# Window attention and a routed feed-forward on one core: the logit bias of the maxima moved from TensorE to ScalarE, and one TensorE signal per feed-forward chunk

### What is the reference?

```python
# attention: 16 heads of 8; windows of 64 tokens, every 32 tokens, and the last window once more
q, k, v = (split_heads(x @ w + b) for w, b in ((Wq, bq), (Wk, bk), (Wv, bv)))
scores = einsum("bhnqd,bhnkd->bhnqk", qw, kw) / sqrt(8) + pos_bias[None, :, None]   # pos_bias: 16 x 64 x 64
ow = einsum("bhnqk,bhnkd->bhnqd", softmax(scores), vw)
merged = (overlapping windows summed) / counts
x = layernorm(x + merged @ Wo + bo)
# feed-forward: 8 experts, hidden 256, the two best of each token
vals, idx = top_k(x @ router_w.T, 2)
g = sigmoid(vals); g = g / g.sum()
x = layernorm(x + sum over e of g_e * ((silu(x @ w_gate[e]) * (x @ w_up[e])) @ w_down[e]))
```

### What was edited?

ScalarE copies the float32 bias into each of the two PSUM banks of `score_ps`, as soon as VectorE has taken the maximum of that bank; the maximum is taken by single banks, and TensorE waits per bank. Its four bias matmuls for the maxima go; a set of matmuls at the start writes both tiles once. The bias of the transposed logits stays on TensorE. In the feed-forward TensorE signals once per chunk (`chunk_ps`), after the turn of the tokens; the order within a chunk becomes down (of two chunks before), gate and up, turn, and the turned tokens always use one bank. `x1t_sb` shares the memory of `ctxt_sb`.

```diff
-                def bias_s(k, v, ps=score_ps, behind=0):
-                    after(pe, max_done, NU * k + v - behind)
-                    for n in range(2):
-                        for a in range(2):
-                            rows = slice(64 * a, 64 * a + 64)
-                            pe.matmul(ps[rows, n, :], fold[:, rows], bias_hl[:, 0, n * 512:n * 512 + 512],
-                                      start=True, stop=False, skip_group_check=True)
...
+                def seed_s(k, v, ps=score_ps, behind=0):
+                    for n in range(2):
+                        after(act, max_done, 2 * (NU * k + v - behind) - 1 + n)
+                        act.copy(ps[:, n, :], bias_f[:, n * 512:n * 512 + 512]).then_inc(seeded, 1)
...
                         if u == 2 and there(i + 1):
                             v_copy(i + 1, 1 - par, 0)
+                        if u < NU - 1 and there(i + 1):
+                            seed_s(i + 1, u + 1)
+                        if u == NU - 1 and there(i + 2):
+                            seed_s(i + 2, 0)
                         if u == 3 and not first:
                             x1_copy(i - 1, 1 - par)
...
                 def maximum(k, par, v, ps=score_ps):
-                    dve.wait_ge(s_ready, NU * k + v + 1)
-                    dve.tensor_reduce(neg_max[:, par, v, :], ps[:, :, :].rearrange("p b (h k) -> p (b h) k", k=W),
-                                      AX_X, ALU.max, negate=True).then_inc(max_done, 1)
+                    for n in range(2):
+                        dve.wait_ge(s_ready, 2 * (NU * k + v) + n + 1)
+                        dve.tensor_reduce(neg_max[:, par, v, 8 * n:8 * n + 8], ps[:, n, :].rearrange("p (h k) -> p h k", k=W),
+                                          AX_X, ALU.max, negate=True).then_inc(max_done, 1)
...
                 def scores(k, par, v, ps=score_ps):
...
-                    products(ps, par, v, 0, 1).then_inc(s_ready, 1)
+                    for n in range(2):
+                        pe.wait_ge(seeded, 2 * (NU * k + v) + n + 1)
+                        products(ps, par, v, 0, 1, n).then_inc(s_ready, 1)
...
                 def silu(s):
-                    act.wait_ge(gate_ps, s + 1)
+                    act.wait_ge(chunk_ps, s + 1)
...
                 def scale(s):
-                    dve.wait_ge(y_ps, s + 1)
+                    dve.wait_ge(chunk_ps, s + 1 + LATE)
...
-                for s in range(SLOT_CHUNKS):
+                for s in range(SLOT_CHUNKS + LATE):
...
-                    gate_up(s)
+                    if s >= LATE:
+                        last = down(s - LATE, e_of[s - LATE])
+                    if s < SLOT_CHUNKS:
+                        last = gate_up(s)
...
                     if s + 2 < SLOT_CHUNKS:
-                        turn(s + 2)
-                    if s:
-                        down(s - 1, e_before)
-                down(SLOT_CHUNKS - 1, e_of)
+                        last = turn(s + 2)
+                    last.then_inc(chunk_ps, 1)
```

More of the change, by code:

```diff
@@ L111, in build @@
         b_o = sb("b_o", [P, P])
-        bias_hl = sb("bias_hl", [P, 2, 1024], F16)
+        bias_f = sb("bias_f", [P, 1024])
+        bias_hl = sb("bias_hl", [P, 1024], F16)
         wgu_sb = sb("wgu_sb", [P, E, 2, 2 * HID])
@@ L147, in build @@
         res = sb("res", [P, TT, P])
+        x1t_sb = ctxt_sb
         stats = sb("stats", [P, TT, 6])
@@ L155, in build @@
         euler = sb("euler", [P, TOP * TT])
-        x1t_sb = sb("x1t_sb", [P, TOK])
         logit, top = sb("logit", [P, TT, E]), sb("top", [P, TT, E])
@@ L209, in build @@
         ident_made, v_cleared = sem("ident_made"), sem("v_cleared")
-        bias_in = sem("bias_in")
+        bias_in, bias_f_in = sem("bias_in"), sem("bias_f_in")
         made = sem("made")
@@ L229, in build @@
         s_ready, max_done = sem("s_ready"), sem("max_done")
+        written, seeded = sem("written"), sem("seeded")
         maxt_ps, maxt_ready, rows_in = sem("maxt_ps"), sem("maxt_ready"), sem("rows_in")
@@ L242, in build @@
         fill_made, tables_begun = sem("fill_made"), sem("tables_begun")
-        gate_ps, up_ps, silu_done, h_done = sem("gate_ps"), sem("up_ps"), sem("silu_done"), sem("h_done")
-        y_ps, scaled, result_out = sem("y_ps"), sem("scaled"), [sem(f"result_out{n}") for n in range(RBUF)]
+        chunk_ps, silu_done, h_done = sem("chunk_ps"), sem("silu_done"), sem("h_done")
+        scaled, result_out = sem("scaled"), [sem(f"result_out{n}") for n in range(RBUF)]
         final_in = [sem(f"final_in{n}") for n in range(AHEAD)]
@@ L286, in table_value @@
             return eng.value_load(table[0:1, s:s + 1], min_val=0, max_val=largest)
-        def turned_ps(s):
-            return bank[1 if s < 2 * HT * HBUF or s % 2 else 0][:, 0:HALF]
         with nc.Block() as block:
@@ L313, in _ @@
                 sp.dma_start(rw_sb[:, :], rw_t).then_inc(rw_in, 16)
-                for n, src in ((0, bias), (1, bias_t)):
-                    for rows in (0, 64):
-                        sp.dma_start(prob[rows:rows + 64, n, :], src).then_inc(bias_in, 16)
+                for rows in (0, 64):
+                    sp.dma_start(prob[rows:rows + 64, 1, :], bias_t).then_inc(bias_in, 16)
+                for rows in (0, 64):
+                    sp.dma_start(bias_f[rows:rows + 64, :], bias).then_inc(bias_f_in, 16)
                 def halves_out(k, par):
@@ L349, in stacks_s @@
                 def stacks_s(k, par):
-                    after(sp, s_ready, NU * (k - 1))
+                    after(sp, s_ready, 2 * NU * (k - 1))
                     settle(sp)
@@ L661, in ctx_copy @@
                     act.wait_ge(ctx_done, NU * (k + 1))
+                    after(act, logit_ps, k)
                     after(act, wo_ps, k)
                     act.activation(ctxt_sb[:, :], ctx_ps[:, :], ACT.Identity, bias=b_v[:, :], scale=1.0).then_inc(ctxt_ready, 1)
+                def seed_s(k, v, ps=score_ps, behind=0):
+                    for n in range(2):
+                        after(act, max_done, 2 * (NU * k + v - behind) - 1 + n)
+                        act.copy(ps[:, n, :], bias_f[:, n * 512:n * 512 + 512]).then_inc(seeded, 1)
                 def step(i, par, first, last):
@@ L701, in weights_in @@
                 def weights_in(s, e):
-                    after(act, up_ps, s + 1 - WBUF)
+                    after(act, chunk_ps, s + 1 - WBUF)
                     settle(act)
@@ L707, in high @@
                 def high(s):
-                    act.wait_ge(xt2_ps, s + 1)
-                    after(act, up_ps, s + 1 - HBUF)
+                    if s < 2:
+                        act.wait_ge(xt2_ps, s + 1)
+                    else:
+                        act.wait_ge(chunk_ps, s - 1)
                     settle(act)
-                    act.copy(x_hi[:, s % HBUF, :], turned_ps(s)).then_inc(x_high, 1)
+                    act.copy(x_hi[:, s % HBUF, :], bank[1][:, 0:HALF]).then_inc(x_high, 1)
                 def silu(s):
-                    act.wait_ge(gate_ps, s + 1)
+                    act.wait_ge(chunk_ps, s + 1)
                     after(act, h_done, s - 1)
@@ L721, in _ @@
                     qk_copy(k)
+                act.wait_ge(bias_f_in, 32)
+                act.wait_ge(written, 1)
+                for v in range(2):
+                    seed_s(0, v, (score_ps, scoret_ps)[v], 1)
                 act.wait_ge(consts_in, 16 * N_CONST)
@@ L726, in _ @@
                 v_copy(0, 0, 1)
+                for v in range(2, NU):
+                    seed_s(0, v, (score_ps, scoret_ps)[v % 2], 1)
+                seed_s(1, 0)
                 all_steps(act, step)
@@ L749, in _ @@
                                0.0).then_inc(cleared, 1)
-                dve.wait_ge(bias_in, 64)
-                dve.tensor_copy(bias_hl[:, :, :], prob[:, :, :]).then_inc(dve_made, 1)
+                dve.wait_ge(bias_in, 32)
+                dve.tensor_copy(bias_hl[:, :], prob[:, 1, :]).then_inc(dve_made, 1)
                 dve.wait_ge(dve_made, 1)
-                dve.tensor_tensor(bias_hl[64:128, :, :], prob[64:128, :, :], bias_hl[64:128, :, :],
+                dve.tensor_tensor(bias_hl[64:128, :], prob[64:128, 1, :], bias_hl[64:128, :],
                                   ALU.subtract).then_inc(dve_made, 1)
@@ L1007, in low @@
                     dve.wait_ge(x_high, s + 1)
-                    after(dve, up_ps, s + 1 - HBUF)
                     settle(dve)
-                    dve.tensor_tensor(x_lo[:, s % HBUF, :], turned_ps(s), x_hi[:, s % HBUF, :].bitcast(F32),
+                    dve.tensor_tensor(x_lo[:, s % HBUF, :], bank[1][:, 0:HALF], x_hi[:, s % HBUF, :].bitcast(F32),
                                       ALU.subtract).then_inc(x_low, 1)
@@ L1014, in hidden @@
                     dve.wait_ge(silu_done, s + 1)
-                    dve.wait_ge(up_ps, s + 1)
-                    after(dve, y_ps, s + 1 - HBUF)
+                    dve.wait_ge(chunk_ps, s + 1)
```

(53 more changed lines are left out.)

### What does the profiler show before the change?

One profiled execution on the slowest core, in us unless ns is written; L12 is line 12 of the kernel. 1 busy time (PEld: TensorE's weight loads), 2 busy tenths in 40 slices (PEclk: granted clock), 3 DMA queues, 4 the chain that ended last, 5 costly groups with the idle time before them and its releaser, 6 DMA issues. The chain is left out here.

```text
span 805.4 us, 33669 instructions
## 1 busy us (share of the span) xinstructions
PE 679.9 (84%) x13562; PEld 553.4 (69%) x13562; DVE 514.3 (64%) x1623; ACT 371.9 (46%) x546; POOL 431.0 (54%) x483
## 2 busy tenths in 40 slices
PE   4499998999979889898898998977999999999100
PEld 2266767767767667676676766756999999999000
DVE  7635666657566576665666755754789666666176
ACT  2133343333434334344343343334767777776048
POOL 8520243544435454354453554436777777777745
PEclk9999999999999999999999999998999999999655
DMA  5883335424454244443443434003433543332196
GB/s 152 229 268 107 120 116 141 133 84 129 137 126 133 80 143 128 124 137 89 145 124 113 137 117 137 17 22 86 136 88 107 152 115 106 107 107 74 52 358 269
DMA packets 84025, 103.56 MB, mean 129 GB/s; under 512 B 15936, under 2 KB 70592, under 8 KB 83872
## 3 DMA queue, kind: packets, MB, share of 16 engines
q1 hardware_dynamic: 75232, 83.57, 35.2%
q0 software_dynamic: 8640, 17.84, 6.9%
HBM read 60.12 MB, written 40.79 MB: 125 GB/s over the span
## 5 line engine op out<-in xcount | busy, mean ns | idle before, releaser
L760 DVE TENSOR_REDUCE neg_max<-score_ps 128x16 f32<-128x1024 f32 x109 | 133.4, 1224 | 142.3 <-PE score_ps L1166 139.7
L281 POOL DMA_INDIRECT slots<-rows_sb,slot_at x128 | 127.3, 995 | 146.5 <-PE o_ps L1219 120.0
L672 ACT ACTIVATE prob<-scoret_ps 128x1024 f32<-128x1024 f32 x112 | 114.7, 1024 | 178.9 <-PE scoret_ps L1166 178.9
L537 POOL DMA_INDIRECT results<-scaled_sb,result_at x142 | 136.9, 964 | 43.0 <-issue 40.3
L1203 PE MATMUL scoret_ps<-max_rows,half 128*64 128x512 bf16 x448 | 68.4, 382 | 29.7 <-DMA max_rows<-maxt_sb 27.1
L1219 PE MATMUL o_ps<-v_sb,prob 128*32 128x18 f32 x7168 | 88.3, 187 | 3.2 <-issue 2.5
L1219 PEld LDWEIGHTS o_ps<-v_sb,prob 128*32 128x32 f32 x7168 | 75.2, 110 | 14.7 <-issue 7.6
L705 ACT CAST w_slot<-wgu_sb 128x1024 fp32r x71 | 74.6, 1051 | 0.4 <-issue 0.3
L1186 PE MATMUL scoret_ps<-bias_hl,fold 128*64 128x512 f16 x448 | 70.1, 393 | 0.9 <-ACT prob L672 0.9
L1166 PE MATMUL scoret_ps<-blocks,stack 128*64 128x256 f16 x920 | 70.8, 274 | 0.0
L1166 PEld LDWEIGHTS scoret_ps<-blocks,stack 128*64 128x64 f16 x920 | 52.6, 111 | 24.1 <-issue 1.8
(11 more groups left out here) (177 smaller groups left out, 1506.4 us busy)
## 6 DMA issues: line engine op xcount, KB each, us to landing
scratch<-qk_hl SPq DMA_DIRECT2D x128, 128.0 KB
stack<-scratch SPq DMA_DIRECT2D x32, 512.0 KB, 4.3
blocks<-scratch SPq DMA_DIRECT2D x128, 128.0 KB, 3.9
xin<-slots SPq DMA_DIRECT2D x71, 130.0 KB
blocks<-results SPq DMA_DIRECT2D x16, 512.0 KB, 6.3
x_sb<-in_x SPq DMA_DIRECT2D x16, 256.0 KB, 3.9
out<-y_sb SPq DMA_DIRECT2D x16, 256.0 KB, 4.0
results<-scaled_sb,result_at POOLq DMA_INDIRECT x142, 2.3
```

Of the source, the lines that this page charges most:

```text
L281: nc.gpsimd.indirect_dma_start(slots, bass.IndirectOffsetOnAxis(ap=slot_at[:, k % 2, n:n + 1], axis=0), rows_sb[:, k % 2, n // TT, n % TT, ...
L537: pool.indirect_dma_start(results, bass.IndirectOffsetOnAxis(ap=result_at[s % RBUF][:, t:t + 1], axis=0), scaled_sb[:, s % RBUF, t, :], No ...
L672: act.activation(prob[:, (par + u) % 2, :], scoret_ps[:, :, :].rearrange("p b c -> p (b c)"), ACT.Exp).then_inc(exp_done, 1)
L760: dve.tensor_reduce(neg_max[:, par, v, :], ps[:, :, :].rearrange("p b (h k) -> p (b h) k", k=W), AX_X, ALU.max, negate=True).then_inc(max_ ...
```

### How fast was the old version?

| what | before |
|---|---|
| median of 3 runs | 805.39 us (802.32 to 808.28) |
| the profiled execution: time / span | 807.12 us / 805.4 us |
| mean granted TensorE clock | 0.955 |
| TensorE matmul busy | 679.9 us (84%) |
| VectorE busy | 514.3 us (64%) |
| ScalarE busy | 371.9 us (46%) |
| GpSimd busy | 431.0 us (54%) |

### What was expected?

The prediction took TensorE as nearly always busy in attention and feed-forward; with nearly all of the 48 us saving lost, about +3 us in the attention and +2 us in the feed-forward, it forecast 810 us, between 794 and 824.

### What happened to the run time?

Run time went up by 1.2%.

The changed kernel takes 817.32 us (median of 10 runs, 810.68 to 821.44), against 806.9 us for the kernel before in the same rounds (802.32 to 811.6). The ratio is 1.012, with a 95% interval of 1.0079 to 1.016: about 1.2% slower.

The account below looks back on a forecast made before the run.

Parts of the forecast that it names:

- The later signal closes a loop of about 2.4 us, shorter than a chunk's 2.56: Feed-forward: silu, product, low part and turn after the later signal take about 2.4 us, within a chunk's 2.56.
- About 2 us lost in the feed-forward: Feed-forward: TensorE should stall only where VectorE does routing beside the loop, about +2 us.
- nearly all of the 48 us is lost: Attention: dropping four bias matmuls saves at most 3.0 us a step, 48 us; seeds queued behind ScalarE's copies lose nearly all.
- The last maximum of a step up to 0.5 us later, +3 us in the attention: Attention: VectorE takes the last maximum behind the routing, in two pieces; 0 to 0.5 us later in 16 steps, about +3 us.
- The other side, 785 or 765 us: Attention: TensorE's stalls are shorter than thought; six 0.43 us slots a step come through, 41 us, giving 765; half gives 785.

### Why was the prediction right, and where its sum was wrong?

The prediction said 810 us, 794 to 824, with chances of 0.22 for faster, 0.43 for within 1% and 0.35 for slower. The time was 817.32 us, 10.4 over the kernel before; it lies in the range, just past the outcome with the largest chance. The sum behind it was another: it had +3 us in the attention and +2 in the feed-forward, and the stages gave +7.0 at the start, -7.1 in the attention's steps and +9.6 in the feed-forward. That the total came near is in part luck: a loss at the start that was not foreseen cancels a gain in the steps that was not expected.

**The main cause is the feed-forward: TensorE reads the next expert's number from memory between the turn of the tokens and the down matmuls, behind the turn's wait for VectorE's low part.** The feed-forward half alone made the kernel 1.6% slower (821.03 us, ratio 1.0161), the attention half alone left it where it was (ratio 1.0007), and with that read moved ahead of the turn the whole change took 809.23 us (ratio 1.0003). From the first silu to the end it then took 243.3 us, against 251.9 with the change as made and 242.3 before.

- *The later signal closes a loop of about 2.4 us, shorter than a chunk's 2.56: wrong, and the step that failed.* The sum looked at silu, product, low part and turn within one chunk and found slack. The loop runs over two chunks and through TensorE's own list. From a chunk's signal, the end of a turn, to the end of the low part it took 1.74 us (640.84 to 642.58). TensorE's list then had the read of 0.30 us, which started at 642.7, and the address steps and waits ahead of down, which the trace does not time one by one; down began 1.06 us after the low part (643.64). Down, gate, up and turn took 2.81 to the end of the next turn (646.45). Together 5.61, and two chunks took 5.62. TensorE's own work for two is 5.09 (measured with the read moved), so every second chunk shows a gap. Over 70 chunks, moving the read took 16.2 of the 19.7 us away (200.9 to 184.7); what holds the other 3.5 was not looked for.
- *About 2 us lost in the feed-forward: mis-sized; it measured 9.6.* It would have been nearer to the full 19.7 if GpSimd had not been behind: before, its last store came 18.6 us after the last silu, after it came 8.0 us after it. The prediction had not seen that GpSimd's stores ended the stage.
- *The seeds (ScalarE's copies of the bias) stand in its list behind the copies of v, q and k, and nearly all of the 48 us is lost: right in the loss, and the reason is shown for a part of it.* Of 3.0 us a step 0.48 came through, 7.1 us in 15 steps. With the seeds ahead of those copies and nothing else altered a step took 31.09 us in place of 32.05 and the kernel 801.17 us in place of 817.32. So the copies ahead cost 0.96 us a step; what holds back the other half of the 3.0 us was not tried.
- *The last maximum of a step up to 0.5 us later, +3 us in the attention: wrong in sign.* The steps came out 7.1 us shorter in sum. With the seeds early the steps became 1.44 us shorter than before (32.53 to 31.09), so the maxima's chain had not set their length.
- *The start was not in the sum, and was 7.0 us later.* The bias for the maxima no longer goes through VectorE's cast, so the cast waits for two loads in place of four. It stood ready at about 11.4 us (the second load was issued at 6.8 and landed 4.6 later) behind VectorE's 6.88 us clear, and GpSimd's next instruction that reads memory, at 11.68 us, was not through until 19.0. The four kernels with the seeds and without a hold on the cast showed this (7.31 to 7.32 us for that instruction), the two without the seeds did not (0.61), and holding the cast back for the other two loads alone restored 0.61 and brought the first copy of `ctx_ps`, which ends the first step's attention, from 78.5 back to 71.5 us. In the time this took off 3.1 us by the medians; in the profiled execution later stages took 3.7 us of the 7.0 back, and why is open.
- *The other side, 785 or 765 us, did not come.* It supposed that most or half of the saved slots come through; with the seeds ahead of the copies about half do (1.44 of 3.0 us a step), and the kernel takes 801.17 us even with the slow chunks.

### What carries over to other kernels?

When signals are merged, write down each engine's list around the wait and walk the loop until it closes, over as many iterations as the buffers span; register reads and address steps of the sequencer belong in it, and they are best placed behind long work, not behind a wait. Work moved to an idle engine takes its place in that engine's list: 46% busy said nothing, the copies ahead of the seeds decided. And a condition that is met earlier can cost time too: look at what the freed instruction holds while it queues.

### What did the hardware show unexpectedly?

A read of a number from memory took 0.30 us of TensorE's sequencer (the part of the engine that works through its list). In the kernel before it stood behind eight down matmuls and no idle time showed; behind a wait, two chunks took 5.62 us in place of 5.09. The Trainium skill, in "Perfetto Trace Analysis", section "Sequencer Loop", says that a sequencer pushes an engine instruction into a queue and starts executing a control instruction itself. The trace agrees, since the same read shows no gap where work was queued ahead of it.

A VectorE cast that had not begun kept GpSimd from an instruction that reads memory: recorded from 17.91 us, it held GpSimd from 11.68 us on while a clear of 6.88 us ran before it. The clear itself did not hinder GpSimd (the same cast of 0.61 us and a subtraction of 1.15 us ran beside it in the kernel before), and GpSimd's writes without a read were not held either (a fill of 0.21 us went through at 15.13 while the mask behind it, at 15.42, was stuck, in the run with the cast held back, whose four loads had landed by 13.7). That the hold begins when the cast becomes ready rests on these two placings of one cast. The Trainium skill, in "SBUF — State Buffer", section "Who interferes with whom", says of VectorE instructions in a two-port mode, which casts can enter, that the first of the two engines to issue gets the shared ports for its whole instruction and the other fully blocks. The trace agrees in kind, but here the holding began 6.2 us ahead of the cast's recorded start.
